# A two-layer decoder on one core: routing weights inside the causal attention, reordered drains, and a relative-attention stage in one block

## The edit

Three things are changed.

`moe_gates` is taken apart into `gate_programs`, whose pieces run inside the causal attention: the router matmuls before its first scores, the VectorE chain one operation a step from step 24 on, the transposes (as matmuls with the identity) after the last exponential, and the store at the end of the attention.

In `attention_stage` the steps at which batches are joined and sent out are moved, and VectorE computes the next batch's reciprocal before it takes an output.

In `relative_stage` the projections and the 64 steps become one block: tiles of the projections share the memory of `pT`; each batch is projected and its queries turned and stored before the next, and the queries of the first two batches are loaded right behind their stores; position outputs go through DRAM by quarter batches; and VectorE masks the near values behind its two copies of the transposed weights, not ahead of them.

```diff
-            JOIN_STEP = {STEPS + 2 + 4 * b: b for b in range(B - 1)}
-            OUT_STEP = {STEPS + 7 + 4 * b: b for b in range(B - 1)}
+            JOIN_STEP = {STEPS + 2: 0, STEPS + 4: 1, STEPS + 9: 2}
+            OUT_STEP = {STEPS + 8: 0, STEPS + 12: 1}
 
 ...
+                    if gates:
+                        gates.route(pe)
                     pe.wait_ge(left, 2 * B)
 ...
+                        if step in OUT_STEP:
+                            output(OUT_STEP[step])
                         if step in JOIN_STEP:
                             join(JOIN_STEP[step])
-                        if step in OUT_STEP:
-                            output(OUT_STEP[step])
+                        if gates and step == S_LAG:
+                            pe.wait_ge(gates.copied, 1)
+                    if gates:
+                        pe.wait_ge(exped, 2 * STEPS)
+                        gates.turn(pe)
+                    output(B - 2)
 ...
+                    chain = gates.chain(dve) if gates else None
+                    if gates:
+                        next(chain)
                     for step in range(STEPS):
 ...
+                        if gates and step >= GATE_STEP:
+                            next(chain, None)
                         dve.wait_ge(scored, step + 1)
 ...
-                    for b in range(B):
+                    def invert(b):
                         dve.wait_ge(summed, b + 1)
                         if b >= 2:
                             dve.wait_ge(joined, b - 1)
+                        nc.vector.reciprocal(inverse[:, b % 2, :], g.ps[:, 2 * (b % 2), :]).then_inc(inverted, 1)
+
+                    def add_out(b):
+                        dve.wait_ge(made, b + 1)
+                        take(b, g.ps[:, 2 * (b % 2), :]).then_inc(taken, 1)
+
+                    for b in range(B):
                         if b < B - 1:
-                            nc.vector.reciprocal(inverse[:, b % 2, :], g.ps[:, 2 * (b % 2), :]).then_inc(inverted, 1)
+                            invert(b)
+                        if b >= 1:
+                            add_out(b - 1)
 ...
-                        dve.wait_ge(made, b + 1)
-                        take(b, g.ps[:, 2 * (b % 2), :]).then_inc(taken, 1)
+                    add_out(B - 1)
 ...
+class gate_programs:
 ...
+    def route(self, pe):
+        pe.wait_ge(self.g.weights_loaded[3], 16)
+        for n in range(self.tiles):
+            last = self.nc.tensor.matmul(self.logits[:, n, :], self.xn[:, n // QT, bass.ts(n % QT, 128)],
+                                         self.g.w("router"), start=True, stop=True)
+        last.then_inc(self.routed, 1)
+
+    def turn(self, pe):
+        pe.wait_ge(self.chosen, 1)
+        for t in range(QT):
+            for b in range(B):
+                last = self.nc.tensor.matmul(self.g.ps[32 * b:32 * b + 32, 4, bass.ts(t, 128)],
+                                             self.kept[:, QT * b + t, :], self.g.c("ident"), start=True, stop=True)
+        last.then_inc(self.turned, 1)
+
+    def exp(self, act):
+        act.wait_ge(self.lowered, 1)
+        self.nc.scalar.activation(self.p[:, :, :], self.p[:, :, :], ACT.Exp).then_inc(self.exped, 1)
+
+    def copy(self, act):
+        act.wait_ge(self.turned, 1)
+        self.nc.scalar.activation(self.gT[:, :], self.g.ps[:, 4, :], ACT.Identity).then_inc(self.gT_ready, 1)
+
+    def store(self, sp):
+        sp.wait_ge(self.gT_ready, 1)
+        for b in range(B):
+            sp.dma_start(self.gates_dram[:, b, :], self.gT[32 * b:32 * b + E, :]).then_inc(self.stored, 16)
+        sp.wait_ge(self.stored, 16 * B)
+
+    def chain(self, dve):
 ...
+        dve.wait_ge(self.routed, 1)
+        nc.vector.tensor_copy(p[:, :, :], self.logits).then_inc(self.copied, 1)
+        yield
+        dve.wait_ge(self.copied, 1)
+        nc.vector.tensor_reduce(most[:, :], p[:, :, :], AX.X, ALU.max, negate=True).then_inc(self.step, 1)
+        yield
 ...
-def moe_gates(nc, g, xn, gates_dram, gates_ready):
 ...
-        ffn_attention(nc, g, xn, h)
         gates_dram = nc.dram_tensor("gates_scratch", [E, B, T], fp32, kind="Internal").ap()
+        ffn_attention(nc, g, xn, h, gates_dram)
 ...
-        moe_gates(nc, g, xn, gates_dram, gates_ready)
 ...
+                def project(b):
+                    for n in range(3):
+                        if b >= 2:
+                            pe.wait_ge(copied, 3 * (b - 2) + n + 1)
+                        w = g.w("aqkv")[:, n * D:(n + 1) * D]
+                        if n < 2:
+                            nc.tensor.matmul(g.ps[:, 2 * n + b % 2, :], w, xn[:, b, :], start=True, stop=True)\
+                                .then_inc(projected, 1)
+                        else:
+                            for t in range(QT):
+                                last = nc.tensor.matmul(g.ps[:, 4 + b % 2, bass.ts(t, 128)],
+                                                        xn[:, b, bass.ts(t, 128)], w, start=True, stop=True)
+                            last.then_inc(projected, 1)
+
+                def swap(b):
+                    pe.wait_ge(copied, 3 * b + 1)
+                    if b >= 2:
+                        pe.wait_ge(q_out, b - 1)
+                    for t in range(QT):
+                        last = nc.tensor.matmul(g.ps[:, 6 + b % 2, bass.ts(t, 128)], q[:, b, bass.ts(t, 128)],
+                                                g.c("to_dh"), start=True, stop=True)
+                    last.then_inc(swapped, 1)
+
+                pe.wait_ge(g.weights_loaded[5], 16)
+                for b in range(B):
+                    project(b)
+                    swap(b)
+                pe.wait_ge(set_up, 3)
 ...
+                pe.wait_ge(copied, 3 * B)
+                pe.wait_ge(bias_added, 1)
+                pe.wait_ge(less, 2 * OCT + 2)
+
                 def score(s):
 ...
+                    if s < NSTEPS:
+                        free_pT(s)
+                        for idx in range(2):
+                            dve.wait_ge(turned, 4 * s + idx + 1)
+                            nc.vector.tensor_copy(pT_of(s, QUAD_ORDER[idx]), turned_of(4 * s + idx))\
+                                .then_inc(dve_pT, 1)
                     if 1 <= s <= NSTEPS:
                         dve.wait_ge(near_done, s)
 ...
                             .then_inc(masked, 1)
-                    if s < NSTEPS:
-                        free_pT(s)
-                        for idx in range(2):
-                            dve.wait_ge(turned, 4 * s + idx + 1)
-                            nc.vector.tensor_copy(pT_of(s, QUAD_ORDER[idx]), turned_of(4 * s + idx))\
-                                .then_inc(dve_pT, 1)
 ...
                 for b in range(B):
-                    sp.wait_ge(o_done, STEPS_B * (b + 1))
-                    sp.dma_start(o_dram[b].rearrange("a p d -> p a d"), o[:, b % 2, :, :]).then_inc(o_stored, 16)
-                    sp.wait_ge(o_stored, 16 * (b + 1))
-                    if b >= 1:
+                    sp.wait_ge(q_out, b + 1)
+                    sp.dma_start(q_dram[b * T:(b + 1) * T, :].rearrange("(t p) c -> p t c", p=128),
+                                 q_tok[:, b, :, :]).then_inc(q_stored, 16)
+                    if b < 2:
+                        sp.wait_ge(q_stored, 16 * (b + 1))
+                        load_queries(b)
+                sp.wait_ge(q_stored, 16 * B)
+                for n in range(GROUPS):
+                    b, qt = divmod(n, QT)
+                    sp.wait_ge(o_done, GS * (n + 1))
+                    octets = slice(16 * qt, 16 * qt + 16)
+                    sp.dma_start(o_dram[b, octets].rearrange("a p d -> p a d"), o[:, b % 2, octets, :])\
+                        .then_inc(o_stored, 16)
+                    sp.wait_ge(o_stored, 16 * (n + 1))
+                    if qt == QT - 1 and b + 2 < B:
+                        load_queries(b + 2)
+                    if b >= 1 and qt == 0:
                         sp.wait_ge(joined, b)
-                    rows = o_dram[b].rearrange("a p d -> (a p d)")\
-                        .rearrange("(t n h two d) -> two n t h d", t=QT, n=64, two=2, d=HD)
-                    for n in range(2):
-                        for t in range(QT):
-                            sp.dma_start(ot[64 * n:64 * n + 64, t, :].rearrange("p (h d) -> p h d", d=HD),
-                                         rows[n, :, t]).then_inc(ot_loaded, 16)
-                    if b + 2 < B:
-                        load_queries(b + 2)
+                    rows = o_dram[b, octets].rearrange("a p d -> (a p d)")\
+                        .rearrange("(n h two d) -> two n h d", n=64, two=2, d=HD)
+                    for two in range(2):
+                        sp.dma_start(ot[64 * two:64 * two + 64, qt, :].rearrange("p (h d) -> p h d", d=HD),
+                                     rows[two]).then_inc(ot_loaded, 16)
```

(42 more changed lines are left out.)

256 lines of the change are left out of this document (134 added, 122 removed).

## The program it belongs to

```python
def _sparse_path(x, router_w, ew1, ew2, ew3, moe_norm_w):
    xt = x.reshape(-1, d)
    probs = jax.nn.softmax(xt @ router_w, axis=-1)
    topw, topi = jax.lax.top_k(probs, K)               # K = 2 of E = 8
    ...
    moe_out = jnp.sum(topw[:, :, None] * sel, axis=1).reshape(b, s, d)

def _dense_path(x, wq, wk, wv, wo, ...):
    scores = jnp.einsum('bqhd,bkhd->bhqk', q, k) / np.sqrt(hd)
    scores = jnp.where(causal, scores, jnp.finfo(scores.dtype).min)
    attn = jax.nn.softmax(scores, axis=-1)
    o = jnp.einsum('bhqk,bkhd->bqhd', attn, v).reshape(b, s, d)
    h = x + rmsnorm(o @ wo, attn_norm_w)
    ...
```

## Baseline

| | before |
|---|---|
| median of 3 runs | 1489.88 us (1484.61 to 1497.74) |
| the profiled execution's own time | 1488.59 us |
| its span | 1486.9 us |
| busy: TensorE / VectorE / ScalarE / GpSimd | 1159.3 (78%) / 839.2 (56%) / 712.7 (48%) / 306.2 (21%) us |
| causal attention, 275 to 385 us: TensorE / VectorE / ScalarE busy | 94.7 / 84.8 / 83.6 of 110 us |
| granted TensorE clock, whole span | 0.906 |

### Profiler output for the unedited kernel

How to read it: one execution, slowest core, us unless ns; L and a number is a source line. 1 busy time by engine, 2 the same in 40 slices (tenths; PEclk the granted TensorE clock), 3 DMA queues, 4 the chain that set the end, 5 groups by cost and what they waited for, 6 DMA issues and landing times. The chain is left out here.

```text
span 1486.9 us, 35646 instructions
## 1 busy us (share of the span) xinstructions
PE 1159.3 (78%) x14780; PEld 578.3 (39%) x14780; DVE 839.2 (56%) x1359; ACT 712.7 (48%) x1328; POOL 306.2 (21%) x639
## 2 busy tenths in 40 slices
PE   5677677888858997578999999999676655588886
PEld 2222332333233442246666666666443223122221
DVE  3575336777632323237666666666226342799994
ACT  4100443777522223536665665555232332389894
POOL 1443010333202322034223223222002101100000
PEclk9999866999968998689999999999889886699998
DMA  4000006111005320140030030110200000611100
GB/s 163 1 0 0 1 0 213 46 46 46 3 0 115 70 44 0 72 72 4 3 24 4 3 24 3 10 11 3 17 1 0 0 1 1 214 36 47 36 24 30
DMA packets 133665, 51.61 MB, mean 35 GB/s; under 512 B 103113, under 2 KB 125657, under 8 KB 132858
## 3 DMA queue, kind: packets, MB, share of 16 engines
q1 hardware_dynamic: 133506, 49.34, 14.3%
HBM read 33.12 MB, written 15.81 MB: 33 GB/s over the span
## 5 line engine op out<-in xcount | busy, mean ns | idle before, releaser
L1728 DVE TENSOR_REDUCE re_nmax<-ps 128x1 f32<-128x512 f32 x256 | 158.9, 683 | 113.1 <-PE ps L1562 113.1
L1577 PE MATMUL ps<-const,re_p 128*128 128x128 f32 x1024 | 154.8, 284 | 33.0 <-DVE re_pT L1743 26.6
L1695 ACT ACTIVATE re_p<-ps,re_nmax 128x512 f32<-128x512 f32 x256 | 154.5, 693 | 16.2 <-DVE re_nmax L1728 16.2
L850 DVE TENSOR_REDUCE ga_nmax<-ps 128x2 f32<-128x1024 f32 x128 | 147.9, 1217 | 14.3 <-PE ps L656 14.2
L1684 ACT ACTIVATE re_pT<-ps 128x512 f32<-128x512 f32 x128 | 76.6, 598 | 162.0 <-PE ps L1577 162.0
L783 ACT ACTIVATE ga_pt<-ps 128x512 f32<-128x512 f32 x256 | 139.2, 598 | 30.6 <-PE ps L691 28.9
L1577 PEld LDWEIGHTS ps<-const,re_p 128*128 128x128 f32 x1024 | 109.1, 142 | 63.4 <-ACT re_p L1695 47.2
L850 DVE TENSOR_REDUCE da_nmax<-ps 128x2 f32<-128x256 f32 (+3 forms) x128 | 102.3, 822 | 38.3 <-PE ps L667 36.9
L783 ACT ACTIVATE da_pt<-ps 128x512 f32<-128x512 f32 (+3 forms) x256 | 97.5, 438 | 46.6 <-PE ps L691 45.6
L1743 DVE COPY re_pT<-ps 128x512 f32<-128x512 f32 x128 | 82.6, 686 | 22.9 <-PE ps L1577 22.2
L710 PE MATMUL ps<-ga_pt,ga_v 128*9 128x256 f32 x1024 | 81.1, 385 | 9.6 <-ACT ga_osum L796 9.4
(11 more groups left out here) (384 smaller groups left out, 2020.9 us busy)
## 6 DMA issues: line engine op xcount, KB each, us to landing
ex_gates<-gates_scratch SPq DMA_DIRECT2D x4, 2048.0 KB, 14.7
da_stacks<-da_qkparts SPq DMA_DIRECT2D x8, 384.0 KB, 3.1
da_qst<-da_stacks SPq DMA_DIRECT2D x32, 96.0 KB, 2.3
da_kst<-da_stacks SPq DMA_DIRECT2D x32, 96.0 KB, 2.4
ga_stacks<-ga_qkparts SPq DMA_DIRECT2D x8, 384.0 KB, 3.1
ga_qst<-ga_stacks SPq DMA_DIRECT2D x32, 96.0 KB
ga_kst<-ga_stacks SPq DMA_DIRECT2D x32, 96.0 KB
da_stacks<-da_qkparts SPq DMA_DIRECT2D x8, 256.0 KB, 3.1
```

The costliest lines, as they stand in the source:

```text
L850: nc.vector.tensor_reduce(nmax[:, u % 2, :, pr, qt], g.ps[:, score_bank[step]:score_bank[step] + 2, 0:keys_of(qt)], AX.X, ALU.max, negate= ...
L1577: last = nc.tensor.transpose(g.ps[:, T_BANK + tile % 2, bass.ts(kt, 128)], p[:, QUAD_ORDER[idx], bass.ts(kt, 128)], g.c("ident"))
L1695: nc.scalar.activation(p[:, quad, :], g.ps[:, S_BANK + quad, :], ACT.Exp, bias=nmax[:, s % 2, idx:idx + 1]).then_inc(exped, 1)
L1728: nc.vector.tensor_reduce(nmax[:, s % 2, idx:idx + 1], g.ps[:, S_BANK + quad, :], AX.X, ALU.max, negate=True).then_inc(maxed, 1)
```

## Expected

Stages in a row with barriers bound the kernel, so a microsecond cut from one stage's path is one of the total. Routing 19 + drains 5 + 3 + relative front 8 + end 5 - mask 2 = 38 us, giving 1452 us, range 1440 to 1465.

## Measured

Run time went down by 3.0%.

The changed kernel took 1444.07 us (median of 4 runs, 1441.75 to 1450.43) beside 1489.29 us of the kernel before on the same chip (1484.61 to 1497.74): ratio 0.9697, 95% interval 0.9644 to 0.975. The profiled execution took 1444.19 us; its span is 1442.5 us, 44.4 less than before.

What follows compares the result with a forecast made beforehand.

Steps and rivals of the forecast that it cites:

- the end of the relative stage: Relative stage's end: TensorE waits 11.6 us for outputs through DRAM; with a quarter of the bytes left last, about 5 us gained.
- the routing stage left the path: Between causal attention and experts: 22.1 us, in which a chain of 0.29 us VectorE operations runs alone, goes; net 19.
- The price inside the attention: Causal attention: router matmuls (7.0 us) fit ahead of scores waiting for DMA; half of 5.5 us of VectorE operations shows.
- The front of the relative stage: Relative stage's front: first queries land near 644, projections (to 644.3) bound it, first maximum near 648: 8 us gained.
- The drains: Ends of both attentions: reciprocals in VectorE's waits and earlier joins save about 5 us in the causal, 3 in the grouped.
- The mask: Relative stage: masking behind the copies changes little in the 64 steps; in tail steps it may cost 2 us.

## Review

### Why the prediction was right

I forecast 1452 us, a range of 1440 to 1465, and faster; measured were 1444.07. The terms of the sum were of the right kind, and three of them off in size. The total is off by 7.9 us, about as much as one term alone, the end of the relative stage; that the other errors nearly cancel is luck.

**Main cause, as forecast: the routing stage left the path.** Between the causal attention's norm and the experts 22.1 us went to a block with little beside it. I had put them down to a chain of 0.29 us VectorE operations; that chain is only 6.1 us of them, beside 7.0 for the router matmuls at a granted clock of 0.50, 5.6 for transposes and copies and 3.3 from the store to the experts' first matmul. Nearly all of it left the path, so the term held. The stretch from the attention's last output to the experts went from 39.4 to 18.2 us, 21.2 less, nearly half of the 44.4 us. Put back alone as a block, routing made the kernel 1467.21 us, about 23 more than with the change, with the stretch at 39.4 us again; some 19 of the 23 are routing's, and most of the rest lies in the relative stage, whose code is the same.

**The price inside the attention was taken at 3 us and is 1.5 to 2.** I had let half of the 5.5 us of inserted VectorE operations show. From first exponential to last maximum the attention takes 133.2 us before, 134.7 with the change, and 132.7 in the changed kernel without the chain (133.9 to 135.1 over the other runs with it). The router matmuls cost nothing that shows, as forecast: they start the first scores 1.9 us later, but the load of the row maxima, for which the first transposed scores wait, is issued by SyncE behind twelve other stores, 43.5 us behind the norm's start in both kernels. The chain is cheap since it is spread one operation to a step; in two bursts the same operations cost 6.9 us more. So routing gives 19 to 20 us net, against a forecast of 19.

**The mis-sized term: the end of the relative stage,** from the last row maximum of its 64 steps to the next stage's first squares. I forecast 5 us, from one 11.6 us wait of TensorE and a quarter of the bytes in the last step. It gave 12.9 (32.3 to 19.4; nine other runs with the same end took 19.6 to 22.5). I had read the wait, which begins only where TensorE runs out of other work, and not the transfers and what comes after them. The store went from 9.2 to 4.2 us, the loads from 7.4 to 3.1, and the work from landing to the next norm from 10.8 to 7.1: behind the wait of 10.71 us the granted clock was 0.50 and the matmuls took 1.93 us, behind the wait of 1.44 us it was 1.00 and they took 1.06. With outputs sent by batch again, this end took 30.1 us instead of 19.4; ten matmuls during the wait whose results nobody reads, which kept the clock at 1.00, brought it to 27.6. So 8 to 9 us are the transfers' and 2.5 to 3.7 the clock's. The clock's part was luck in the measured profile: of ten profiled runs with quarters two kept 1.00 up to the squares (7.1 us of work); in seven the clock fell behind the 1.94 us in which TensorE stands idle ahead of the next stage's first matmul (8.1 us), and in one already behind a wait of 1.85 us for the outputs (9.9 us). Nor does the store's time go by its bytes: 256 KB in pieces of 32 bytes took 7.9 to 9.2 us in four runs, a quarter of it 3.1 to 4.7 us in ten.

**The front of the relative stage (from its norm to its first row maximum): 8 forecast, 9.2 measured, and the reason holds:** the first queries are stored and loaded right after their projection. With the loads of the first two batches put behind all four stores, the front took 40.1 us, against 31.5 with early loads and 40.7 before. I had expected the projections to end last; in the trace they end about when the loads land, and GpSimd waits for the loads (at 624.47 us), since the first store is issued only at 613.57, behind 21 issues of table loads. Moving that store ahead of five of them gained nothing (32.3 us).

**The drains (from an attention's last row maximum to its last output): 8 forecast, 5.2 measured, and half of the reason was wrong.** I put the gain down to reciprocals in VectorE's waits and to earlier joins. VectorE's order alone, with the joins and outputs at their old steps, shortens the two drains by 4.6 and 3.6 us, 8.2 in all. The moved steps take 1.6 and 1.3 us back: the output matmul then starts after the reciprocal has ended, and not under it, and VectorE waits 2.50 and 2.81 us for it; in the grouped drain the last values, which stand behind it and the next join in TensorE's program, are copied 1.0 us later. With the first output alone two steps earlier the drains took 25.1 and 27.6 us instead of 27.5 and 28.2. These are single runs, and the causal drain scatters by 1.5 us; the grouped one does not.

**The mask, 2 us in the tails by the forecast, shows no cost:** 396.7 us for the 64 steps with the mask in its old place, 396.8 in the new one, one run each. The 1.3 us by which the 64 steps are longer than before are no more than scatter (395.5 to 398.9 us over all runs), which would also hide the 2 us.

The errors add up: of 38 us forecast, the relative end gave 7.9 more, the front 1.2, routing and the 64 steps 0.7 each, and the drains 2.8 less. That makes 45.7; a start that was 2.4 us longer and other untouched stretches 1.1 shorter leave the 44.4 us of the two spans.

### What to carry to other kernels

Small steps of a serial chain can be put one by one into an engine's idle moments inside a neighbouring loop: 19 operations of 0.29 us then cost some 2 us, and 9 in two bursts, where the routing block as a whole had cost 22. Price a round trip through DRAM by its store, its loads and the clock of the work behind them, from issue to the next stage, and not by the one wait in the waits view. When the order on one engine changes, do not move the other engine's steps in the same edit without measuring each: here one half of the edit was worth 8.2 us and the other lost 2.9.

### What the runs showed of the hardware

**TensorE's clock in thinly filled stretches is not the same from run to run.** In the grouped stage, before its attention, the granted clock lies at 0.50 to 0.51 for about 30 us. Windows of the changed kernel (us; busy time and instructions of TensorE's matmuls, of its weight loads, of VectorE, ScalarE and GpSimd; granted clock of TensorE; share of DMA; GB/s):

```profile
1183.10:1193.10 10.00, 0.00 (x0) 0.00 (x0) 0.00 (x0) 0.00 (x0) 0.20 (x1) 0.50 0.01 2
1193.10:1203.10 10.00, 8.40 (x10) 2.30 (x11) 2.38 (x5) 1.56 (x4) 1.48 (x4) 0.50 0.00 0
```

and with 17 matmuls of 128x512 whose results nobody reads, put into two waits there:

```profile
1183.20:1193.20 10.00, 8.03 (x20) 3.33 (x18) 0.00 (x0) 0.00 (x0) 0.19 (x1) 1.00 0.01 3
1193.20:1203.20 10.00, 6.76 (x18) 1.97 (x16) 5.18 (x16) 3.71 (x9) 1.47 (x4) 1.00 0.00 0
```

Six of the profiled runs, that of the kernel before among them, then came back to full clock (88.6 to 89.8 us from the norm to the first maximum), four stayed low for longer (95.4 to 97.0) and three lay between (91.1 to 93.5), with the same code in that stage. That is some 8 us of scatter, and it hides changes of a few microseconds elsewhere. With the added matmuls it was 83.9 us.

**A reciprocal on VectorE is dear.** 128x512 elements took 3.35 us, a copy of the same shape 0.69. ScalarE gives the inverse for the last batch by a logarithm and an exponential of 0.60 and 0.63 us (413.27 to 414.53 in the changed kernel's timeline).
